# A new order of work on ScalarE and VectorE in a fused state-space and FP4 feed-forward kernel

## The chip, the cores and the metric

The kernel runs on one core of a Trainium2 chip, and the metric is device time in microseconds (us), lower is better. The core has a matrix engine (TensorE, PE in the profile, its weight loads PEld), three engines for elementwise work (VectorE or DVE, ScalarE or ACT, GpSimd or POOL) and a queue for transfers (SyncE or SP). They run side by side, each through its own list of instructions in order, and wait for each other only through semaphores.

## The reference

Two layers, each followed by a residual sum and a layer norm, over x of 32 sequences x 512 steps x 256 features:

```
u = gelu(x @ W_u.T + b_u) * sigmoid(x @ W_g.T + b_g)
s_t = s_{t-1} @ A.T + u_t @ Bm.T ;  y_t = s_t @ Cm.T + D      # scan over the steps
x = layernorm(x + y)
q(v): in blocks of 16 along a row, scale = max|v| / 6, round v/scale to the FP4 grid, times scale
h = silu(q(x) @ q(w_gate).T) * (q(x) @ q(w_up).T)             # 256 -> 704
x = layernorm(x + q(h) @ q(w_down).T)                         # 704 -> 256
```

All is float32 to the outside. The matmuls get float32 accuracy by splitting an operand into a high part (fp32r) and a low part (what the high part lacks), three matmuls for one.

## The kernel before, in words

The first third of the time (scan_block, carry_block) prepares weights and the states; the change does not touch it. The rest is tile_block: 128 tiles of 128 rows x 256 features go through a software pipeline. One **iteration** of the loop does for nine tiles in a row one stage each, named from the middle tile `mid`: `new` (4 ahead: x + y, first norm's sums), `quant` (3 ahead: normalise x, scale it to the grid), `nxt` (1 ahead: transpose the quantised x), `mid` (gate and up matmuls, silu, h), `prev` (1 behind: quantise h), `old` (2 behind: transpose h, down matmul), `late` (3 behind: residual sum) and `done` (4 behind: second norm, store). Eight iterations make a **round**; rounds 3 to 14 are one hardware loop. In every second iteration a tile "projects" (six matmuls of 512 columns that bring y for two tiles), in the others the state takes a half step (six of 256 columns, and an addition on VectorE). I call them projecting tiles and step tiles.

Nothing schedules this at run time: each engine's list stands in the code as one function `iteration`, in the order in which it is written. What stands in it around the change:

- TensorE (L1277): transposes of h blocks 4 and 5, of x, of h blocks 0 to 3 (into PSUM banks HT_B and HT_A); gate, 12 matmuls; the step if any; then L1318 to 1321: for blocks 4 and 5 (256 columns, bank HT_B) and 0 to 3 (512 columns, HT_A) a matmul with minus the identity that takes the rounded high part off the transposed h, so that the bank then holds the low part; projection if any; up, 6 matmuls; down, 17 matmuls, which read `hT_hi` and `hT_lo`. The first of the minus matmuls waits for `hT_hi` (ScalarE) and `xT_lo` (VectorE).
- ScalarE (L1363): waits for the norm factors, copies `hT_hi` of blocks 4 and 5, (S_hi), normalises x (L1383), copies `xT_hi`, `hT_hi` of blocks 0 to 3, takes |h| (L1399), second norm (L1402), `hT_lo` twice (L1408), silu, two sums of squares, |x| (L1433, into the PSUM bank of the step).
- VectorE (L1448): residual sum (L1455), h times its inverse scale (L1461), `xT_lo` (L1467), maximum of x per block (L1470) and scales (L1474, L145), first rounding of h (L135), reciprocal, second rounding of h (L150), x + y (L1494), state step (L1499), h (L1504), maximum of h (L1507), then x's two roundings (L135, L1517) with h's scale between (L145), reciprocal (L1522).
- GpSimd (L1175): x + D (L1182) in projecting tiles, S_lo (L1188) twice a round, grid x times unit (L1193), grid h times unit (L1201, L1205), x times inverse scale (L1211), norm factors (L1222 to 1228).

Of the kernel before, what the change touches and what calls it, by code (L numbers as in the profile page):

```python
# [18 lines left out]
F32 = mybir.dt.float32  # L19
F32R = mybir.dt.float32r  # L20
ACT = mybir.ActivationFunctionType
ALU = mybir.AluOpType
# [913 lines left out]
def tile_block(nc, allocator, sem, bank, w_pair, r_even, ident, Dbc, A2_hi, A2_lo, CC_hi, CC_lo, x_tok,  # L936
               last_state, guT_hi, guT_lo, wdT_hi, wdT_lo, wd_tail, x_rows, out_rows):
    with ExitStack() as stack:
# [101 lines left out]
        hT_rest = sem("hT_rest")  # L1040
        hT_lo_ready = sem("hT_lo_ready")
        minus_ready = sem("minus_ready")
        ffn_ready = sem("ffn_ready")
# [124 lines left out]
        def _(pool):  # L1168
# [6 lines left out]
            def iteration(m, at):  # L1175
# [4 lines left out]
                if new.live and not new.even:  # L1180
                    pool.wait_ge(x_loaded[new.k], 16 * new.m)
                    pool.tensor_tensor(row(new), row(new), Dbc[:, :], ALU.add)\  # L1182
                        .then_inc(x_plus_d, 1)
                if new.live and new.closes is not None:

                    sm, g = new.closes
                    pool.wait_ge(s_new_hi, 2 * sm + g + 1)
                    pool.tensor_tensor(S_lo[:, :, group_cols(g)], local(sm, g), S_hi[:, :, group_cols(g)].bitcast(F32),  # L1188
                                       ALU.subtract).then_inc(s_new_lo, 1)
# [45 lines left out]
        def _(pe):  # L1235
# [41 lines left out]
            def iteration(m, at):  # L1277
                new, nxt, mid, old = (Tile(m, at, n) for n in (AHEAD, 1, 0, -BEHIND))

                if old.live:  # L1280
                    pe.wait_ge(h_q_ready, old.n + 1)
                    pe.wait_ge(h_tail_ready, old.n + 1)

                    need(pe, hT_lo_ready, 2 * old.n)
                    turn(bank[:, HT_B, 0:P], h_q[:, 4 * P:5 * P], True, False)
                    t_ = turn(bank[:, HT_B, P:2 * P], h_q[:, 5 * P:6 * P], False, not nxt.live)
# [26 lines left out]
                if old.live:  # L1313
                    pe.wait_ge(hT_hi_ready, 2 * old.n + 2)
                    if nxt.live:

                        pe.wait_ge(xT_lo_ready, nxt.n + 1)
                    for b, chunks in ((HT_B, slice(4, KCH)), (HT_A, slice(0, 4))):  # L1318
                        part = hT_hi[:, chunks, :].rearrange("p c t -> p (c t)")
                        pe.matmul(bank[:, b, 0:part.shape[1]], minus_ident[:, :], part, start=False, stop=True,  # L1320
                                  skip_group_check=True).then_inc(hT_rest, 1)

# [15 lines left out]
                if old.live:  # L1338
                    pe.wait_ge(hT_lo_ready, 2 * old.n + 2)

                    need(pe, r2_ready, old.n)
                    for c in range(KCH - 1):
                        for i, (a, w) in enumerate(((hT_hi, wdT_hi), (hT_hi, wdT_lo), (hT_lo, wdT_hi))):
                            pe.matmul(bank[:, FFN, 0:DIM], a[:, c, :], w[:, c, :],  # L1344
                                      start=c == 0 and i == 0, stop=False)
                    for a in (hT_hi, hT_lo):
                        mm = pe.matmul(bank[:, FFN, 0:DIM], a[:, KCH - 1, :], wd_tail[:, :],
                                       start=False, stop=a is hT_lo)
                    mm.then_inc(ffn_ready, 1)
# [4 lines left out]
        def _(act):  # L1354
# [8 lines left out]
            def iteration(m, at):  # L1363
# [4 lines left out]
                before = prev.parity  # L1368
                if quant.live or done.live:
                    act.wait_ge(norm_ready, norms)  # L1370
                if old.live:
# [4 lines left out]
                                   ACT.Copy).then_inc(hT_hi_ready, 1)  # L1376
                if new.live and new.closes is not None:
                    sm, g = new.closes
                    act.wait_ge(s_new_ready, 4 * sm + 2 * g + 2)
                    act.activation(S_hi[:, :, group_cols(g)], local(sm, g), ACT.Copy).then_inc(s_new_hi, 1)  # L1380
                if quant.live:

                    act.activation(row(quant), row(quant), ACT.Identity,  # L1383
                                   bias=norm[:, before, 0, 1:2], scale=norm[:, before, 0, 0:1]).then_inc(x1_ready, 1)
                if nxt.live:
# [4 lines left out]
                                   ACT.Copy).then_inc(xT_hi_ready, 1)  # L1390
                if old.live:
                    act.wait_ge(turned_a, old.n + 1)
                    act.activation(hT_hi[:, 0:4, :], bank[:, HT_A, :].rearrange("p (c t) -> p c t", t=P),
                                   ACT.Copy).then_inc(hT_hi_ready, 1)
                if prev.live:
                    act.wait_ge(h_scaled, prev.n + 1)

                    need(act, turned_a, prev.n)
                    act.activation(h_mag, h_of(prev), ACT.Abs, scale=ROUND).then_inc(h_mag_ready, 1)  # L1399
                if done.live:  # L1400

                    act.activation(row(done), row(done), ACT.Identity,  # L1402
                                   bias=norm[:, before, 1, 1:2], scale=norm[:, before, 1, 0:1]).then_inc(out_ready, 1)
                if old.live:
                    for n, (b, chunks) in enumerate(((HT_B, slice(4, KCH)), (HT_A, slice(0, 4)))):
                        act.wait_ge(hT_rest, 2 * old.n + n + 1)
                        part = hT_lo[:, chunks, :].rearrange("p c t -> p (c t)")
                        act.activation(part, bank[:, b, 0:part.shape[1]], ACT.Copy).then_inc(hT_lo_ready, 1)  # L1408
                if mid.live:
# [31 lines left out]
        def _(dve):  # L1441
# [6 lines left out]
            def iteration(m, at):  # L1448

                new, quant, nxt, mid, prev, late = (Tile(m, at, n) for n in (AHEAD, AHEAD - 1, 1, 0, -1, -JOIN))  # L1450
                now = mid.parity
# [6 lines left out]
                if prev.live:  # L1458
# [3 lines left out]
                                             ALU.mult, ALU.mult).then_inc(h_scaled, 1)  # L1462
                if quant.live:
                    dve.wait_ge(x1_ready, quant.n + 1)
                if nxt.live:
                    dve.wait_ge(xT_hi_ready, nxt.n + 1)
                    dve.tensor_tensor(xT_lo[:, nxt.parity], bank[:, HT_B, XT_AT:512].rearrange("p (c t) -> p c t", t=P),  # L1467
                                      xT_hi[:, nxt.parity].bitcast(F32), ALU.subtract).then_inc(xT_lo_ready, 1)
                if quant.live:
                    dve.tensor_reduce(x_amax, blocks16(row(quant)), AX_X, ALU.max, apply_absolute_value=True)\  # L1470
                        .then_inc(x_amax_ready, 1)
                if quant.live:
# [3 lines left out]
                    unit(dve, x_unit[:, quant.parity, :], x_amax, x_scales)  # L1476
                if prev.live:
                    dve.wait_ge(h_mag_ready, prev.n + 1)
                    round_up(dve, h_of(prev), h_mag, h_rounded)
                if quant.live:  # L1480
# [24 lines left out]
                if mid.live:  # L1505
                    dve.wait_ge(h_ready, mid.n + 1)
                    dve.tensor_reduce(h_amax, blocks16(h_of(mid)), AX_X, ALU.max, apply_absolute_value=True)\  # L1507
                        .then_inc(h_amax_ready, 1)
                if quant.live:
                    dve.wait_ge(x_mag_ready, quant.n + 1)  # L1510
                    round_up(dve, x_grid, x_mag, x_rounded)
                if mid.live:
                    dve.wait_ge(h_amax_ready, mid.n + 1)
                    unit(dve, h_unit[:, mid.parity, :], h_amax, h_scales)
                if quant.live:
                    dve.wait_ge(x_rounded, quant.n + 1)
                    dve.scalar_tensor_tensor(x_q[:, quant.parity, :], x_mag, STEP_MIN, x_grid, ALU.max, ALU.subtract,  # L1517
                                             reverse1=True).then_inc(x_grid_ready, 1)
                if mid.live:
# [32 lines left out]
```

## Time and profile before

| what | value |
| --- | --- |
| median of 3 runs | 1550.11 us (1549.83 to 1552.5) |
| the profiled execution, device time | 1550.26 us |
| its span from first to last instruction | 1548.4 us |
| busy: PE, PEld, DVE | 1501.2, 1317.9, 1211.1 us |
| busy: ACT, POOL | 924.6, 685.1 us |
| granted TensorE clock, mean | 0.991 |

The page's busy times cover the whole span; the tile pipeline is the part from about 500 us on, and it is read by windows of one tile or one round. A busy PE is not PE at its peak, since matmuls overlap; there the distance from start to start is what a matmul costs. An instruction's listed duration on VectorE is also longer than the distance to the next one's start, where the next does not need its result.

### The profile page before, as it was taken

Reading aid. Unit: us, or ns where it says so; the run is one execution under the profiler, and the core shown is the slowest. Engines: PE = TensorE matmul, PEld = TensorE weight load, DVE = VectorE, ACT = ScalarE, POOL = GpSimd, SP = SyncE. Lnnn points to the kernel's source line nnn. Section 1 sums busy time; section 2 is a strip of 40 time slices with the busy share of each in tenths; the row PEclk is TensorE's granted clock in tenths of the full one; section 3 lists DMA queues with packets and bytes.
Section 4 is the critical chain, followed back from the end, with each engine's and each line's share of the span. In section 5 each row is a group of like instructions: output and inputs, shape, how many; then the busy total and the mean of one; then the engine's idle time right before and its main releaser. Section 6 shows DMA issues by size and latency. Waiting matters only on the chain.

```text
span 1548.4 us, 29450 instructions
## 1 busy us (share of the span) xinstructions
PE 1501.2 (97%) x8754; PEld 1317.9 (85%) x8754; DVE 1211.1 (78%) x2785; ACT 924.6 (60%) x2094; POOL 685.1 (44%) x1176
## 2 busy tenths in 40 slices
PE   6999999999978999999999999999999999999997
PEld 5788888888866988988989989989988988989886
DVE  3555666665436998999999999999999999999885
ACT  3333333343424776776776776676777777777765
POOL 1001010110005566566556556555665665665663
PEclk9999999999998999999999999999999999999999
DMA  4011111111000000000000000000000000000000
GB/s 148 28 41 41 41 41 41 43 38 55 14 24 1 21 22 28 26 22 27 24 24 24 24 24 24 24 27 21 24 27 20 24 27 22 22 27 24 25 25 25
DMA packets 48928, 46.69 MB, mean 30 GB/s; under 512 B 4336, under 2 KB 48624, under 8 KB 48880
## 3 DMA queue, kind: packets, MB, share of 16 engines
q1 hardware_dynamic: 48192, 45.96, 9.6%
q8 instruction: 25, 0.41, 0.1%
q10 hardware_dynamic: 688, 0.13, 0.1%
q14 instruction: 23, 0.19, 0.0%
HBM read 29.30 MB, written 16.78 MB: 30 GB/s over the span
## 4 chain that ended last, share of the span: by engine, by line
DVE 28%; POOL 16%; issue 14%; ACT 7%; PE 4%; POOLq 0%; DVEq 0%; ACTq 0%; DMA 0%
DVE h_q L150 6%; POOL h_q L1205 5%; POOL x_grid L1211 4%; DVE xT_lo L1467 3%; DVE x_tok L1470 2%; POOL h_q L1201 2%; POOL x_tok L1226 2%; DVE x_grid L135 2%; DVE x_tok L135 2%; ACT bank L1433 2%; DVE x_first L1461 2%; DVE x_tok L1522 2%; DVE x_tok L1474 2%; PE bank L1248 2%; ACT r_even L1383 2%
## 5 line engine op out<-in xcount | busy, mean ns | idle before, releaser
L1248 PE MATMUL bank<-guT_hi,xT_hi 128*128 128x512 f32 (+1 forms) x768 | 299.5, 390 | 0.0
L1248 PE MATMUL bank<-guT_hi,xT_lo 128*128 128x512 f32 (+1 forms) x768 | 287.8, 375 | 0.0
L1248 PE MATMUL bank<-guT_lo,xT_hi 128*128 128x512 f32 (+1 forms) x768 | 286.6, 373 | 0.0
L1201 POOL TENSOR_TENSOR h_q<-h_q,x_tok 128x64 f32<-128x64 f32 x128 | 37.6, 294 | 368.1 <-DVE h_q L150 368.1
L1344 PE MATMUL bank<-wdT_hi,hT_hi 128*128 128x256 f32 x640 | 180.9, 283 | 2.1 <-ACT hT_lo L1408 2.0
L1205 POOL TENSOR_TENSOR h_q<-h_q,x_tok 128x704 f32<-128x704 f32 x128 | 178.4, 1393 | 10.0
L1344 PE MATMUL bank<-wdT_hi,hT_lo 128*128 128x256 f32 x640 | 181.1, 283 | 0.0
L1344 PE MATMUL bank<-wdT_lo,hT_hi 128*128 128x256 f32 x640 | 180.9, 283 | 0.0
L305 POOL TENSOR_TENSOR r_even<-x_tok,Dbc 128x1024 f32 x14 | 33.8, 2413 | 324.5 <-PE bank L340 324.5
L1248 PEld LDWEIGHTS bank<-guT_lo,xT_hi 128*128 128x128 f32 x768 | 145.4, 189 | 21.7
L1248 PEld LDWEIGHTS bank<-guT_hi,xT_lo 128*128 128x128 f32 x768 | 144.5, 188 | 22.1
L494 ACT ACTIVATE u<-bank,bias_u 128x512 f32<-128x512 f32 x64 | 44.2, 690 | 199.2 <-PE bank L320 199.2
L1248 PEld LDWEIGHTS bank<-guT_hi,xT_hi 128*128 128x128 f32 x768 | 145.2, 189 | 18.2
L594 DVE SCALAR_TENSOR_TENSOR u<-gate,u 128x512 f32<-128x512 f32 x64 | 46.5, 727 | 140.3 <-ACT gate L498 140.3
L1360 ACT ACTIVATE squares<-r_even,x_tok 128x256 bf16 (+1 forms) x248 | 128.3, 517 | 31.6 <-DVE r_even L1494 16.7
L1240 PE MATMUL bank<-ident,h_q 128*128 128x128 f32 x768 | 126.8, 275 | 4.4 <-POOL h_q L1205 4.1
L1375 ACT ACTIVATE hT_hi<-bank 128x256 fp32r<-128x256 f32 x128 | 49.4, 386 | 135.0 <-POOL x_tok L1228 129.3
L1408 ACT ACTIVATE hT_lo<-bank 128x256 fp32r<-128x256 f32 (+1 forms) x256 | 111.7, 491 | 30.6 <-PE bank L1320 30.6
L1344 PEld LDWEIGHTS bank<-wdT_hi,hT_hi 128*128 128x128 f32 x640 | 121.7, 190 | 3.4 <-ACT hT_lo L1408 3.4
L1344 PEld LDWEIGHTS bank<-wdT_hi,hT_lo 128*128 128x128 f32 x640 | 122.3, 191 | 0.0
L1344 PEld LDWEIGHTS bank<-wdT_lo,hT_hi 128*128 128x128 f32 x640 | 121.9, 190 | 0.0
L1433 ACT ACTIVATE bank<-x_grid 128x256 f32<-128x256 f32 x128 | 49.6, 388 | 114.2 <-POOL x_grid L1211 114.1
(207 smaller groups left out, 4410.4 us busy)
## 6 DMA issues: line engine op xcount, KB each, us to landing
out_dram<-r_even SPq DMA_DIRECT2D x124, 128.0 KB, 1.7
x_tok<-in_L_attn_x_dram SPq DMA_DIRECT2D x30, 512.0 KB, 3.6
r_even<-in_L_attn_x_dram SPq DMA_DIRECT2D x60, 128.0 KB, 2.1
r_even<-in_L_attn_x_dram SPq DMA_DIRECT2D x2, 512.0 KB, 5.6
w_all<-in_L_ffn_w_down_dram SPq DMA_DIRECT2D x1, 704.0 KB, 7.7
w_all<-in_L_ffn_w_gate_dram SPq DMA_DIRECT2D x1, 640.0 KB, 5.5
w_all<-in_L_ffn_w_up_dram SPq DMA_DIRECT2D x1, 640.0 KB, 6.6
x_first<-in_L_attn_x_dram SPq DMA_DIRECT2D x4, 128.0 KB, 2.1
```

What stands on the lines that cost most here:

```text
L135: dve.scalar_tensor_tensor(grid, mag, STEP_MIN, grid, ALU.max, ALU.add).then_inc(ready, 1)
L150: dve.scalar_tensor_tensor(mag, mag, STEP_MIN, grid, ALU.max, ALU.subtract, reverse1=True).then_inc(ready, 1)
L1201: pool.tensor_tensor(blocks16(h_q[:, INNER:KCH * P]), blocks16(h_mag[:, INNER - KLAST:INNER]), spread(h_unit[:, prev.parity, (INNER - KLAS ...
L1205: pool.tensor_tensor(blocks16(h_mag), blocks16(h_mag), spread(h_unit[:, prev.parity, :], P, INNER), ALU.mult).then_inc(h_q_ready, 1)
L1211: pool.tensor_tensor(blocks16(x_grid), blocks16(row(quant)), spread(x_inv, P, DIM), ALU.mult).then_inc(x_scaled, 1)
L1240: return pe.matmul(out, block, ident[:, :], start=first, stop=last, is_transpose=True)
L1248: mm = pe.matmul(flat[:, a:b], x[:, kh, :], w[:, kh, a:b], start=i == 0, stop=i == len(todo) - 1)
L1344: pe.matmul(bank[:, FFN, 0:DIM], a[:, c, :], w[:, c, :], start=c == 0 and i == 0, stop=False)
L1360: act.activation(squares[:, :], x, ACT.Square, bias=sums[:, now, which:which + 1], scale=-float(DIM), accum_out=var[:, now, which:which + ...
L1375: act.activation(hT_hi[:, 4:KCH, :], bank[:, HT_B, 0:2 * P].rearrange("p (c t) -> p c t", t=P), ACT.Copy).then_inc(hT_hi_ready, 1)
L1408: act.activation(part, bank[:, b, 0:part.shape[1]], ACT.Copy).then_inc(hT_lo_ready, 1)
L1433: act.activation(x_mag, x_grid, ACT.Abs, scale=ROUND).then_inc(x_mag_ready, 1)
```

## The change

Five edits in tile_block, all of them of order and place:

- ScalarE: `hT_hi` of blocks 4 and 5, `xT_hi` and |h| now stand first, ahead of the wait for the norm factors; `hT_hi` of blocks 0 to 3 comes after |h|; the first norm follows; S_hi after it.
- VectorE: x's two roundings are done one iteration later (`rescaled`, 2 ahead), right behind the scaling of h, and next to each other. The first rounding of h stands ahead of x's maximum, the second behind x's reciprocal.
- The low part of h's blocks 4 and 5 is a subtraction on VectorE, out of bank HT_B, and no longer a matmul and a copy. The minus matmul that is left no longer waits for `xT_lo`. A new semaphore tells of the tail's low part.
- GpSimd: S_lo is taken one iteration after S_hi, so in a step tile, where there is no x + D.

```diff
@@ gpsimd
-                if new.live and new.closes is not None:
-                    sm, g = new.closes
+                if quant.live and quant.closes is not None:
+                    sm, g = quant.closes
@@ tensor
                 if old.live:
                     pe.wait_ge(hT_hi_ready, 2 * old.n + 2)
-                    if nxt.live:
-                        pe.wait_ge(xT_lo_ready, nxt.n + 1)
-                    for b, chunks in ((HT_B, slice(4, KCH)), (HT_A, slice(0, 4))):
-                        part = hT_hi[:, chunks, :].rearrange("p c t -> p (c t)")
-                        pe.matmul(bank[:, b, 0:part.shape[1]], minus_ident[:, :], part, start=False, stop=True,
-                                  skip_group_check=True).then_inc(hT_rest, 1)
+                    part = hT_hi[:, 0:4, :].rearrange("p c t -> p (c t)")
+                    pe.matmul(bank[:, HT_A, :], minus_ident[:, :], part, start=False, stop=True,
+                              skip_group_check=True).then_inc(hT_rest, 1)
...
-                    pe.wait_ge(hT_lo_ready, 2 * old.n + 2)
+                    pe.wait_ge(hT_lo_ready, old.n + 1)
+                    pe.wait_ge(hT_tail_lo_ready, old.n + 1)
@@ vector
+                if rescaled.live:
+                    dve.wait_ge(x_mag_ready, rescaled.n + 1)
+                    round_up(dve, x_grid, x_mag, x_rounded)
+                    dve.wait_ge(x_rounded, rescaled.n + 1)
+                    dve.scalar_tensor_tensor(x_q[:, rescaled.parity, :], x_mag, STEP_MIN, x_grid, ALU.max,
+                                             ALU.subtract, reverse1=True).then_inc(x_grid_ready, 1)
...
+                if old.live:
+                    dve.wait_ge(hT_hi_ready, 2 * old.n + 1)
+                    dve.tensor_tensor(hT_lo[:, 4:KCH, :], bank[:, HT_B, 0:2 * P].rearrange("p (c t) -> p c t", t=P),
+                                      hT_hi[:, 4:KCH, :].bitcast(F32), ALU.subtract).then_inc(hT_tail_lo_ready, 1)
```

VectorE before, from the h product of a step tile into the start of the next iteration (x_first and x_tok are h or the small scales; x_grid and x_q belong to x):

```order
L1504 TENSOR_TENSOR x_tok<-bank,x_tok 128x704 [waits ffn_up_ready,silu_ready]
L1507 TENSOR_REDUCE x_tok<-x_tok 128x44 [waits h_ready]
L135 SCALAR_TENSOR_TENSOR x_grid<-bank,x_grid 128x256 [waits x_mag_ready]
L145 TENSOR_SCALAR x_tok<-x_tok 128x44 [waits h_amax_ready]
L1517 SCALAR_TENSOR_TENSOR x_q<-bank,x_grid 128x256 [waits x_rounded]
L1522 RECIPROCAL x_tok<-x_tok 128x44 [waits h_scales]
L1455 SCALAR_TENSOR_TENSOR r_even,x_tok<-bank,r_even 128x256 [waits ffn_ready]
L1461 SCALAR_TENSOR_TENSOR x_tok<-x_tok 128x704 [waits h_inv_ready]
L1467 TENSOR_TENSOR xT_lo<-bank,xT_hi 128x256 [waits xT_hi_ready,x1_ready]
L1470 TENSOR_REDUCE x_tok<-r_even 128x16
L1474 TENSOR_SCALAR x_tok<-x_tok 128x16 [waits x_amax_ready]
L145 TENSOR_SCALAR x_tok<-x_tok 128x16
```

The same place after:

```order
L1513 TENSOR_TENSOR x_tok<-bank,x_tok 128x704 [waits ffn_up_ready,silu_ready]
L1516 TENSOR_REDUCE x_tok<-x_tok 128x44 [waits h_ready]
L145 TENSOR_SCALAR x_tok<-x_tok 128x44 [waits h_amax_ready]
L1524 RECIPROCAL x_tok<-x_tok 128x44 [waits h_scales]
L1454 SCALAR_TENSOR_TENSOR r_even,x_tok<-bank,r_even 128x256 [waits ffn_ready]
L1460 SCALAR_TENSOR_TENSOR x_tok<-x_tok 128x704 [waits h_inv_ready]
L135 SCALAR_TENSOR_TENSOR x_grid<-bank,x_grid 128x256 [waits x_mag_ready]
L1466 SCALAR_TENSOR_TENSOR x_q<-bank,x_grid 128x256 [waits x_rounded]
L1470 TENSOR_TENSOR xT_lo<-bank,xT_hi 128x256 [waits xT_hi_ready]
L135 SCALAR_TENSOR_TENSOR x_tok<-h_q,x_tok 128x704 [waits h_mag_ready]
L1479 TENSOR_TENSOR hT_lo<-bank,hT_hi 128x256 [waits hT_hi_ready,x1_ready]
L1482 TENSOR_REDUCE x_tok<-r_even 128x16
```

The two roundings of x went from behind the maximum of h to behind the scaling of h in the next iteration, a subtraction for hT_lo came in ahead of x's maximum, and the steps of h's scale now stand back to back, each waiting for the one ahead.

ScalarE, a step tile before, from its first instruction to silu:

```order
L1375 ACTIVATE hT_hi<-bank 128x256 [waits ffn_ready,turned_b,norm_ready]
L1383 ACTIVATE r_even<-r_even,x_tok 128x256
L1389 ACTIVATE xT_hi<-bank 128x256 [waits ffn_up_ready,turned_b]
L1393 ACTIVATE hT_hi<-bank 128x512 [waits turned_a]
L1399 ACTIVATE h_q<-x_first 128x704 [waits turned_a,h_scaled]
L1402 ACTIVATE r_even<-r_even,x_tok 128x256
L1408 ACTIVATE hT_lo<-bank 128x256 [waits hT_rest]
L1408 ACTIVATE hT_lo<-bank 128x512 [waits hT_rest]
L1420 ACTIVATE x_tok<-bank 128x704 [waits h_grid_ready,ffn_gate_ready]
```

The same tile after:

```order
L1372 ACTIVATE hT_hi<-bank 128x256 [waits ffn_ready,turned_b]
L1378 ACTIVATE xT_hi<-bank 128x256 [waits ffn_up_ready,turned_b]
L1384 ACTIVATE h_q<-x_first 128x704 [waits turned_a,h_scaled]
L1389 ACTIVATE hT_hi<-bank 128x512 [waits turned_a,norm_ready]
L1393 ACTIVATE r_even<-r_even,x_tok 128x256
L1401 ACTIVATE r_even<-r_even,x_tok 128x256
L1406 ACTIVATE hT_lo<-bank 128x512 [waits hT_rest]
L1418 ACTIVATE x_tok<-bank 128x704 [waits h_grid_ready,ffn_gate_ready]
```

|h| (h_q out of x_first, which waits for VectorE's h_scaled) now stands ahead of the 512-column hT_hi, and one copy of hT_lo is gone.

## Rows read from the trace of the kernel before

**Rows 1.** The page, part 1: busy us, share of the span, instructions.

```profile
PE 1501.2 (97%) x8754; PEld 1317.9 (85%) x8754; DVE 1211.1 (78%) x2785; ACT 924.6 (60%) x2094; POOL 685.1 (44%) x1176
```

**Rows 2.** Windows, us: a step tile, one round, fifteen rounds (columns: first row).

```profile
core 0: us, PE busy (x) PEld busy (x) DVE busy (x) ACT busy (x) POOL busy (x), PEclk, DMA share, GB/s
963.83:971.61 7.78, 7.78 (x54) 7.25 (x53) 7.12 (x20) 5.80 (x14) 3.89 (x9) 1.00 0.05 17
...
963.83:1029.81 65.98, 65.70 (x411) 59.36 (x410) 59.96 (x149) 47.11 (x114) 39.77 (x71) 1.00 0.08 24
...
502.66:1491.10 988.44, 984.31 (x6129) 889.62 (x6127) 896.75 (x2221) 706.26 (x1708) 596.65 (x1047) 1.00 0.08 24
```

**Rows 3.** Waits in that round: who for whom, us, times, longest.

```profile
DVE x_grid L135 <- ACT bank L1433: 3.0, 7, 0.6
```

**Rows 4.** Source L1320, the minus matmuls: idle ahead of them (us, times).

```profile
  ACT hT_hi L1393: 30.1, 63
  DVE xT_lo L1467: 3.9, 13
```

**Rows 5.** Timeline, TensorE in a step tile: start, us, line, names.

```profile
1001.25 0.28 PE L1257 MATMUL bank<-S_hi,A_lo 128*128 128x256 f32 x1
1001.37 0.52 PE L1320 MATMUL bank<-hT_hi,minus_ident 128*128 128x256 f32 x2
```

**Rows 6.** Timeline, VectorE, one step tile without idle time in it.

```profile
998.50 0.42 DVE L1522 RECIPROCAL x_tok<-x_tok 128x44 f32<-128x44 f32 x1
998.83 0.36 DVE L1455 SCALAR_TENSOR_TENSOR r_even<-bank,r_even 128x256 f32 x1
...
999.12 0.91 DVE L1461 SCALAR_TENSOR_TENSOR x_first<-x_first,x_tok 128x704 f32<-128x704 f32 x1
999.95 0.41 DVE L1467 TENSOR_TENSOR xT_lo<-bank,xT_hi 128x256 fp32r<-128x256 f32 x1
1000.29 0.41 DVE L1470 TENSOR_REDUCE x_tok<-r_even 128x16 f32 x1
1000.73 0.17 DVE L1474 TENSOR_SCALAR x_tok<-x_tok 128x16 f32<-128x16 f32 x1
1000.81 0.17 DVE L145 TENSOR_SCALAR x_tok<-x_tok 128x16 f32<-128x16 f32 x1
1000.98 0.89 DVE L135 SCALAR_TENSOR_TENSOR x_first<-h_q,x_first 128x704 f32<-128x704 f32 x1
...
1001.95 0.85 DVE L150 SCALAR_TENSOR_TENSOR h_q<-h_q,x_first 128x704 f32<-128x704 f32 x1
1002.72 0.42 DVE L1494 SCALAR_TENSOR_TENSOR r_even<-bank,r_even 128x256 f32 x1
...
1003.39 0.88 DVE L1504 TENSOR_TENSOR x_tok<-bank,x_tok 128x704 f32<-128x704 f32 x1
1004.31 0.89 DVE L1507 TENSOR_REDUCE x_tok<-x_tok 128x44 f32<-128x704 f32 x1
```

**Rows 7.** Timeline, GpSimd in a projecting tile: x + D, then x times unit.

```profile
973.71 0.74 POOL L1182 TENSOR_TENSOR r_even<-r_even,Dbc 128x256 f32 x1 [0.36 <-issue]
974.40 1.27 POOL L1193 TENSOR_TENSOR x_q<-x_q,x_tok 128x256 f32<-128x256 f32 x1
```

**Rows 8.** Timeline, VectorE at the same time: the scaling of h.

```profile
974.04 1.16 DVE L1461 SCALAR_TENSOR_TENSOR x_tok<-x_tok 128x704 f32<-128x704 f32 x1
```

**Rows 9.** Timeline, VectorE in another projecting tile: x's scale.

```profile
992.37 0.64 DVE L1474 TENSOR_SCALAR x_tok<-x_tok 128x16 f32<-128x16 f32 x1
```

**Rows 10.** Timeline, GpSimd at the same time: x times unit.

```profile
992.36 0.62 POOL L1193 TENSOR_TENSOR x_q<-x_q,x_tok 128x256 f32<-128x256 f32 x1
```

**Rows 11.** Timeline, GpSimd in the tile of rows 6.

```profile
1002.88 0.30 POOL L1201 TENSOR_TENSOR h_q<-h_q,x_tok 128x64 f32<-128x64 f32 x1 [3.59 <-DVE h_q L150]
...
1004.60 0.62 POOL L1211 TENSOR_TENSOR x_grid<-r_even,x_tok 128x256 f32<-128x256 f32 x1
```

**Rows 12.** Timeline, ScalarE in the tile of rows 6: hT_hi, then |h|.

```profile
999.67 0.60 ACT L1393 ACTIVATE hT_hi<-bank 128x512 fp32r<-128x512 f32 x1
1000.15 0.80 ACT L1399 ACTIVATE h_q<-x_first 128x704 f32<-128x704 f32 x1
```

More of the change, by code:

```diff
@@ L1041, in tile_block @@
         hT_lo_ready = sem("hT_lo_ready")
+        hT_tail_lo_ready = sem("hT_tail_lo_ready")
         minus_ready = sem("minus_ready")
@@ L1282, in iteration @@
                     pe.wait_ge(h_tail_ready, old.n + 1)
-                    need(pe, hT_lo_ready, 2 * old.n)
+                    need(pe, hT_lo_ready, old.n)
+                    need(pe, hT_tail_lo_ready, old.n)
                     turn(bank[:, HT_B, 0:P], h_q[:, 4 * P:5 * P], True, False)
@@ L1368, in iteration @@
                 before = prev.parity
-                if quant.live or done.live:
-                    act.wait_ge(norm_ready, norms)
                 if old.live:
@@ L1376, in iteration @@
                                    ACT.Copy).then_inc(hT_hi_ready, 1)
[L1377 to L1384, printed above, removed]
                 if nxt.live:
@@ L1390, in iteration @@
                                    ACT.Copy).then_inc(xT_hi_ready, 1)
+                if prev.live:
+                    act.wait_ge(h_scaled, prev.n + 1)
+                    need(act, turned_a, prev.n)
+                    act.activation(h_mag, h_of(prev), ACT.Abs, scale=ROUND).then_inc(h_mag_ready, 1)
+                if quant.live or done.live:
+                    act.wait_ge(norm_ready, norms)
                 if old.live:
@@ L1394, in iteration @@
                                    ACT.Copy).then_inc(hT_hi_ready, 1)
[L1395 to L1399, printed above, removed]
+                if quant.live:
+                    act.activation(row(quant), row(quant), ACT.Identity,
+                                   bias=norm[:, before, 0, 1:2], scale=norm[:, before, 0, 0:1]).then_inc(x1_ready, 1)
+                if new.live and new.closes is not None:
+                    sm, g = new.closes
+                    act.wait_ge(s_new_ready, 4 * sm + 2 * g + 2)
+                    act.activation(S_hi[:, :, group_cols(g)], local(sm, g), ACT.Copy).then_inc(s_new_hi, 1)
                 if done.live:
@@ L1404, in iteration @@
                 if old.live:
[L1405 to L1408, printed above, removed]
+                    act.wait_ge(hT_rest, old.n + 1)
+                    part = hT_lo[:, 0:4, :].rearrange("p c t -> p (c t)")
+                    act.activation(part, bank[:, HT_A, :], ACT.Copy).then_inc(hT_lo_ready, 1)
                 if mid.live:
@@ L1448, in iteration @@
             def iteration(m, at):
-                new, quant, nxt, mid, prev, late = (Tile(m, at, n) for n in (AHEAD, AHEAD - 1, 1, 0, -1, -JOIN))
+                new, quant, rescaled, nxt, mid, prev, old, late = (Tile(m, at, n) for n in (
+                    AHEAD, AHEAD - 1, AHEAD - 2, 1, 0, -1, -BEHIND, -JOIN))
                 now = mid.parity
@@ L1462, in iteration @@
                                              ALU.mult, ALU.mult).then_inc(h_scaled, 1)
-                if quant.live:
-                    dve.wait_ge(x1_ready, quant.n + 1)
+                if rescaled.live:
[4 more added lines that the diff above has]
+                                             ALU.subtract, reverse1=True).then_inc(x_grid_ready, 1)
                 if nxt.live:
@@ L1468, in iteration @@
                                       xT_hi[:, nxt.parity].bitcast(F32), ALU.subtract).then_inc(xT_lo_ready, 1)
+                if prev.live:
+                    dve.wait_ge(h_mag_ready, prev.n + 1)
+                    round_up(dve, h_of(prev), h_mag, h_rounded)
+                if quant.live:
+                    dve.wait_ge(x1_ready, quant.n + 1)
+                if old.live:
+                    dve.wait_ge(hT_hi_ready, 2 * old.n + 1)
+                    dve.tensor_tensor(hT_lo[:, 4:KCH, :], bank[:, HT_B, 0:2 * P].rearrange("p (c t) -> p c t", t=P),
+                                      hT_hi[:, 4:KCH, :].bitcast(F32), ALU.subtract).then_inc(hT_tail_lo_ready, 1)
                 if quant.live:
@@ L1476, in iteration @@
                     unit(dve, x_unit[:, quant.parity, :], x_amax, x_scales)
-                if prev.live:
-                    dve.wait_ge(h_mag_ready, prev.n + 1)
-                    round_up(dve, h_of(prev), h_mag, h_rounded)
                 if quant.live:
@@ L1508, in iteration @@
                         .then_inc(h_amax_ready, 1)
-                if quant.live:
-                    dve.wait_ge(x_mag_ready, quant.n + 1)
-                    round_up(dve, x_grid, x_mag, x_rounded)
                 if mid.live:
@@ L1514, in iteration @@
                     unit(dve, h_unit[:, mid.parity, :], h_amax, h_scales)
[L1515 to L1518, printed above, removed]
                 if mid.live:
```

## The prediction

> **What bounds the kernel now.** I read the page's busy times first [rows 1]: PE 97%, but a busy PE overlaps itself, so that number does not tell whether TensorE or VectorE sets the pace. Then windows over the tile pipeline [rows 2]: one round of eight tiles takes 65.98 us, and fifteen rounds 988.44 (65.9 each), so nearly two thirds of the span repeat one round and a saving is worked out there. In the round PE is busy without a gap to speak of and VectorE 59.96 of 65.98. Third, how tight each is. TensorE: a step tile takes 7.78 us with PE busy for all of it [rows 2]; the waits in front of the minus matmuls come to 30.1 + 3.9 us [rows 4], 2.1 a round. So TensorE bounds the round, with a little waiting in projecting tiles, and would need about 63.9 us of it. VectorE has 6.0 us a round in which it is idle, and some in which it is busy but held (below): of the idle time 3.0 is the wait for |x| [rows 3]. The two engines are close, and the change takes from one and gives to the other; so the round is reckoned for both.
>
> **TensorE's side.** Away goes one matmul of 256 columns a tile. It costs the distance between starts, 1001.25 to 1001.37, 0.12 us [rows 5]: 0.96 a round. With the 2.1 us of waits gone as well the round could come to 62.9 us. That is the most TensorE can give.
>
> **VectorE's side.** I take the starts of a clean step tile [rows 6] and rebuild the new list. Pieces that stay as they are: residual sum and scaling of h 1.12 (998.83 to 999.95), xT_lo 0.34, x's maximum 0.44, scale 0.08, from h's first rounding to x + y 1.74, x + y and step 0.67, h 0.92, last reciprocal 0.33; sum 5.64. What a step costs when the next one needs its result is also there: the maximum lasts 0.41 and the next starts after 0.44, h lasts 0.88 and the next starts after 0.92, so duration plus about 0.035; an independent next starts 0.08 ahead of the end (0.42 becomes 0.34). The new list puts four such pairs side by side that other work stood between before. New pieces: first rounding of x 0.46 (dependent), second 0.34, the low part of h's tail 0.34 (as xT_lo, same shape and sources), x's unit into its reciprocal 0.21, maximum of h into its scale 0.92, that into its reciprocal 0.21; sum 2.48. A step tile is thus **8.12 us**, a projecting one, without the state step's 0.34, **7.78**; a round 63.6 if nothing holds VectorE. The waits that filled the old round are covered: |x| is ready an iteration ahead, |h| starts once h is scaled (0.29 + 0.91 = 1.20 us after the residual sum) and lasts 0.80 [rows 12], so it is ready at about 2.05, and VectorE, with x's roundings in between, comes to it at 2.26.
>
> **Where GpSimd and VectorE collide.** Two places in the trace show it. In a projecting tile h's scaling was issued at 974.04 [rows 8] while x + D ran from 973.71 to 974.45 [rows 7], and took 1.16 where it takes 0.91 [rows 6]. In another, x's scale, 0.17 long when free [rows 6], took 0.64 [rows 9], issued at 992.37 under an x_q product listed until 992.98 [rows 10]. In both the hold is the overlap less about 0.15 (0.41 gave 0.25, 0.61 gave 0.47). And x_q, issued under h's scaling, took 1.27 [rows 7] for 0.62: the second one waits. The Trainium skill has this as a rule, in "SBUF — State Buffer", section "Who interferes with whom": a VectorE instruction with two SBUF inputs, or in a two-port mode, shares a port with GpSimd, and whoever issues second is blocked until the first is through. The rows agree but for the 0.15 us at the end.
>
> Now the new order. x_q starts on GpSimd when x's second rounding ends, with 0.08 of latency (h's rounding ends at 1002.80, GpSimd starts at 1002.88 [rows 6, 11]). Counted from that rounding's start, x_q runs from 0.50 to 1.12; h's first rounding, which reads h and |h| from SBUF, is issued at 0.34 + 0.34 = 0.68. Overlap 0.44, hold **0.30** a tile: bounds 0 (x_q does not hold it) and 0.44 (held to the listed end); I take 0.30 because both measured holds have that 0.15 less. A second one: x_grid on GpSimd starts 2.65 after h's second rounding (1001.95 to 1004.60) and lasts 0.62 [rows 6, 11]. h's scale, a tensor_scalar like the one of [rows 9], comes 0.77 + 0.34 + 0.92 + 0.92 = 2.95 after that rounding in a projecting tile: overlap 0.32, hold **0.18**. In a step tile it is 0.34 later and free. Third, S_lo (two of four step tiles) now starts when h's scaling lets GpSimd go; I estimate that it covers h's first rounding by 0.26 at its end, hold 0.12, and x_q then waits behind the rounding (bounds 0 and 0.4, by where S_lo starts). Gone are the holds of [rows 8, 9], which are not in the 5.64.
>
> **The sum.** Projecting tile 7.78 + 0.30 + 0.18 = 8.26; step tile 8.12 + 0.30 = 8.42, with S_lo 8.24. A round: 4 x 8.26 + 2 x 8.42 + 2 x 8.24 = **66.36 us** against 65.98: 0.38 more. VectorE is the bound then and TensorE waits for it. Fifteen rounds: +5.7. In the last six tiles there is no new x, VectorE has time, and TensorE's 0.12 a tile and a few waits come off: -1. Against the profiled execution's own 1550.26 (span 1548.4; the median is 1550.11, the same): +4.7, **1555.0 us**. GpSimd (39.77 busy of 65.98) and ScalarE (47.11, which loses a copy) [rows 2] have room. The moves of xT_hi and hT_hi to the front of ScalarE's list cost nothing and gain nothing here, since VectorE no longer has idle time for them to fill.
>
> **Rivals.**
> (a) x_q and h's rounding do not collide. Then VectorE would need 63.6 a round, and TensorE sets the tempo through |h|: the minus matmul of blocks 0 to 3 waits for hT_hi, which now stands behind |h|. |h| starts 1.23 after the residual sum, hT_hi about 0.68 later and lasts 0.60 [rows 12], so the matmul starts at about 2.66 with landing. Behind it 14 x 0.12 + 6 x 0.165 us of matmuls (seven of 512, six of 352 columns, by [rows 5]) and 0.3 to land: up is there at 5.63, while VectorE reaches h in a projecting tile at 5.41 without the hold and at 5.71 with it. So 0.22 of wait in four tiles, 64.5 a round: 1550.3 - 15 x 1.48 - 1 = 1527. Against it: three holds of that sort in the rows.
> (b) Slower still: that same chain through |h|. With the hold VectorE is only 0.08 behind up. If the minus matmul starts 0.3 later than I reckon (the norm's factors late, |h| late), VectorE waits in each projecting tile; 0.2 to 0.3 a tile, 4 x 0.25 x 15 = +15, of which the 0.18 hold hides some: about 1564. It decides from 0.1 us of delay.
> (c) Neither collisions nor the chain through |h| matter, and the round comes down to VectorE's clean 63.6, close to TensorE's 62.9: 1550.3 - 15 x 2.38 - 1 = 1514. The Trainium skill ("Perfetto Trace Analysis", section "Identifying the Most-Contended Engine") says to improve the engine with the highest occupancy first, which here is TensorE, and this is what it would give. The sum above does not use it. Against it: the same holds as against (a), and the 0.22 of wait reckoned there.
> (d) The holds last to the listed end of the other instruction, 0.15 more on ten places a round: +1.4 a round, 1576. That is the skill's port rule to the letter; the two measured holds speak against it.
>
> **The numbers.** Forecast case 0.50 (1546 to 1563; the terms of 0.035 and the S_lo bounds make +-0.5 a round), (a) 0.22, (b) 0.15, (c) 0.05, (d) 0.08. A difference of under 0.2%, 3.1 us, can't be told from none. The forecast case splits 0.27 slower, 0.18 same, 0.05 faster. Slower 0.27 + 0.15 + 0.08 = 0.50, same 0.18, faster 0.05 + 0.22 + 0.05 = 0.32. The range takes in the forecast case, (a) and (b), and leaves (c) and (d) out: 1526 to 1567. The forecast case and (b) alone, the side on which most of the chance lies, would be 1546 to 1567.
>
> **What would show it.** Right: no idle time on VectorE inside a round; h's first rounding at 1.19 instead of 0.89 us in six of eight tiles, h's scale at 0.35 in projecting tiles; TensorE waiting at the head of a tile for GpSimd's h_q; 66.4 a round. Wrong: h's first rounding at 0.89 (case a); VectorE idle ahead of h, released by PE (b); no PE wait at a tile's head (c).

## The result: 0.8% slower, and the profile after

| | before | after |
| --- | --- | --- |
| median | 1549.97 us (1549.33 to 1552.5, 4 runs) | 1563.53 us (1560.72 to 1564.33, 4 runs) |
| profiled execution, its span | 1550.26, 1548.4 us | 1560.72, 1558.9 us |
| ratio, 95% interval | | 1.0081 [1.0064, 1.0099] |

The page of after, part 1 (as [rows 1]): VectorE gains 78 us, ScalarE loses 31, TensorE 8.

```profile
PE 1493.6 (96%) x8626; PEld 1303.3 (84%) x8626; DVE 1288.9 (83%) x2913; ACT 893.5 (57%) x1966; POOL 720.1 (46%) x1176
```

Windows of after, as [rows 2]: the first round of the tile pipeline, the round that answers to the one of [rows 2], the last six tiles.

```profile
core 0: us, PE busy (x) PEld busy (x) DVE busy (x) ACT busy (x) POOL busy (x), PEclk, DMA share, GB/s
501.60:570.87 69.27, 66.01 (x402) 58.38 (x401) 64.57 (x157) 45.02 (x104) 42.06 (x68) 1.00 0.07 22
970.28:1036.78 66.50, 65.29 (x403) 58.46 (x401) 64.63 (x157) 45.11 (x106) 42.02 (x71) 1.00 0.07 24
...
1502.39:1547.91 45.52, 41.03 (x249) 37.05 (x250) 37.76 (x79) 26.02 (x58) 23.09 (x47) 0.95 0.05 18
```

The same three stretches before (the middle one is in [rows 2] already):

```profile
502.67:567.74 65.07, 65.07 (x410) 59.38 (x409) 58.83 (x149) 47.06 (x112) 38.57 (x66) 1.00 0.07 23
...
1491.09:1537.51 46.42, 42.54 (x257) 36.95 (x256) 34.81 (x73) 26.94 (x64) 24.37 (x46) 0.97 0.05 18
```

A round goes from 65.98 to 66.50, the first one from 65.07 to 69.27, the last six tiles from 46.42 to 45.52. The timeline of VectorE in after, a step tile (from one scaling of h, L1460, to the next) and the steps around it; compare [rows 6]:

```profile
987.27 0.33 DVE L145 TENSOR_SCALAR x_tok<-x_tok 128x44 f32<-128x44 f32 x1
...
988.26 0.89 DVE L1460 SCALAR_TENSOR_TENSOR x_first<-x_first,x_tok 128x704 f32<-128x704 f32 x1
989.07 0.42 DVE L135 SCALAR_TENSOR_TENSOR x_grid<-bank,x_grid 128x256 f32<-128x256 f32 x1
989.52 0.42 DVE L1466 SCALAR_TENSOR_TENSOR x_q<-bank,x_grid 128x256 f32<-128x256 f32 x1
989.86 0.41 DVE L1470 TENSOR_TENSOR xT_lo<-bank,xT_hi 128x256 fp32r<-128x256 f32 x1
990.19 1.20 DVE L135 SCALAR_TENSOR_TENSOR x_first<-h_q,x_first 128x704 f32<-128x704 f32 x1
991.32 0.41 DVE L1479 TENSOR_TENSOR hT_lo<-bank,hT_hi 128x256 fp32r<-128x256 f32 x1
...
996.65 0.89 DVE L1460 SCALAR_TENSOR_TENSOR x_tok<-x_tok 128x704 f32<-128x704 f32 x1
...
1004.89 0.89 DVE L1460 SCALAR_TENSOR_TENSOR x_first<-x_first,x_tok 128x704 f32<-128x704 f32 x1
```

GpSimd in that tile, x times its unit:

```profile
990.02 0.62 POOL L1194 TENSOR_TENSOR x_q<-x_q,x_tok 128x256 f32<-128x256 f32 x1 [0.81 <-DVE x_q L1466]
```

x_q runs from 990.02 to 990.64, h's first rounding is issued at 990.19 and takes 1.20 instead of 0.89: an overlap of 0.45 holds it 0.31. The step tile takes 8.39 us, the projecting one behind it 8.24. VectorE's waits in nine rounds, first the largest of before, then all of after, and what TensorE's transposes (L1241) waited for in the whole run of after ("issue" is time in which an engine waits for nothing that the profile shows):

```profile
DVE x_grid L135 <- ACT bank L1433: 26.3, 59, 0.6
```

```profile
DVE r_even L1454 <- issue: 2.3, 10, 0.2
```

```profile
  POOL h_q L1206: 54.5, 116
```

In these rounds VectorE's list of waits names no engine any more; the 26.3 us that it had waited for |x| before are gone. TensorE now waits at the head of a tile for GpSimd's h_q, 54.5 us in all, where it had waited 9.8 before.

### The profile page after: what moved, and what is told of

It is laid out like the page before. It is cut to its first block, busy times and chain, and to the rows that moved or that the text cites. A ratio compares the mean times of both kernels' runs of the same rounds, so it can differ in the third digit from the quotient of the medians.

```text
span 1558.9 us, 29032 instructions
## 1 busy us (share of the span) xinstructions
PE 1493.6 (96%) x8626; PEld 1303.3 (84%) x8626; DVE 1288.9 (83%) x2913; ACT 893.5 (57%) x1966; POOL 720.1 (46%) x1176
## 4 chain that ended last, share of the span: by engine, by line
DVE 32%; PE 27%; issue 5%; POOL 4%; ACT 2%; DVEq 0%; ACTq 0%; DMA 0%; POOLq 0%
PE bank L1249 13%; DVE x_tok L1516 4%; PE bank L1241 4%; PE bank L1267 4%; PE bank L1343 3%; POOL h_q L1206 3%; DVE h_q L150 3%; DVE x_tok L1513 2%; DVE x_tok L1460 2%; DVE x_tok L135 2%; DVE x_first L135 2%; DVE x_tok L145 2%; DVE x_q L1466 2%; DVE x_first L1513 2%; DVE x_first L1460 2%
## 5 line engine op out<-in xcount | busy, mean ns | idle before, releaser
L1241 PE MATMUL bank<-ident,h_q 128*128 128x128 f32 x768 | 130.1, 279 | 24.1 <-POOL h_q L1206 24.1
L1241 PEld LDWEIGHTS bank<-ident,h_q 128*128 128x128 f32 x768 | 87.4, 142 | 36.9 <-POOL h_q L1206 30.4
L1194 POOL TENSOR_TENSOR x_q<-x_q,x_tok 128x256 f32<-128x256 f32 x128 | 99.1, 774 | 39.4 <-DVE x_q L1466 33.8
```

What stands on the lines that cost most here:

```text
L1194: pool.tensor_tensor(blocks16(x_q[:, rescaled.parity, :]), blocks16(x_q[:, rescaled.parity, :]), spread(x_unit[:, rescaled.parity, :], P, ...
L1241: return pe.matmul(out, block, ident[:, :], start=first, stop=last, is_transpose=True)
```

## The experiments

Lengths of the round that answers to [rows 2], and of the first round, by windows:

| kernel | median us | round us | first round us |
| --- | --- | --- | --- |
| before | 1549.97 | 65.98 | 65.07 |
| after | 1563.53 | 66.50 | 69.27 |
| e_xq | 1543.89 | 65.27 | 67.76 |
| e_xqsmall | 1542.40 | 65.35 | |
| e_xq_act | 1533.71 | 64.62 | |
| e_xq_early2 | 1543.60 | 65.31 | 67.35 |
| e_all | 1532.59 | 64.66 | 67.49 |
| e_early | 1562.39 | 66.53 | 68.96 |
| e_act | 1561.65 | 66.57 | |
| e_tailpe | 1544.74 | 65.40 | |
| e_xq_act_tailpe | 1541.27 | 65.18 | |
| e_tailonly | 1569.86 | 67.45 | |
| e_slo | 1594.55 | 68.70 | |
| e_xlate | 1691.05 | 75.46 | |

**Is it x_q that holds h's rounding?** One kernel moves it, another shortens it in its place and leaves 240 of the 256 columns of x_q without their unit.

```diff
                     pool.wait_ge(x_grid_ready, rescaled.n + 1)
+                    if prev.live:
+                        pool.wait_ge(h_rounded, prev.n + 1)      # e_xq
-                    pool.tensor_tensor(blocks16(x_q[:, rescaled.parity, :]), ...      # e_xqsmall
+                    pool.tensor_tensor(blocks16(x_q[:, rescaled.parity, 0:16]), ...
```

> The changed kernel, but GpSimd starts x times its unit (x_q) only once h's first rounding on VectorE has ended. Theory (GpSimd's x_q holds h's first rounding by 0.30 us in each tile): the rounding goes from 1.20 to 0.89 us, VectorE's round from 66.5 to about 64.1, and the time to 1563.5 - 14 x 2.4 = about 1530; if TensorE's own chain then sets the pace (rival a of the prediction), 64.5 to 65 a round, 1537 to 1543. Rival (the hold only moves to whatever VectorE runs 0.9 us later, the low part of h's tail or x's maximum): those rows grow by about 0.3 us each tile and the time stays within 1560 to 1567.

> The changed kernel in its own order, but GpSimd multiplies only the first 16 of x_q's 256 columns by their unit (the rest of x stays unscaled, so the output is not the reference's). Theory (x_q in its place holds h's first rounding because both read SBUF in that moment): with x_q some 0.1 us long the rounding falls from 1.20 to about 0.89 us with nothing moved, and the round from 66.5 to about 64.9 to 65.3; 1538 to 1545. Rival (the rounding is long because it is issued right behind xT_lo or waits for |h|, and the gain of moving x_q came from elsewhere): rounding stays at 1.20, time 1560 to 1565.

Both give the same, 1.3% less than after; e_xq, at 0.9958 [0.9944, 0.9972] of before, beats both kernels. First h's first rounding in a projecting tile of e_xqsmall, then a projecting tile of e_xq, all engines (L1251 is the last up matmul, L1505 x + y, L1515 h):

```profile
975.22 0.88 DVE L135 SCALAR_TENSOR_TENSOR x_tok<-h_q,x_tok 128x704 f32<-128x704 f32 x1
```

```profile
990.98 0.88 DVE L135 SCALAR_TENSOR_TENSOR x_tok<-h_q,x_tok 128x704 f32<-128x704 f32 x1
...
991.15 0.59 ACT L1395 ACTIVATE r_even<-r_even,x_tok  x1
...
991.88 0.42 DVE L1481 TENSOR_TENSOR hT_lo<-bank,hT_hi 128x256 fp32r<-128x256 f32 x1
991.94 0.62 POOL L1196 TENSOR_TENSOR x_q<-x_q,x_tok 128x256 f32<-128x256 f32 x1 [1.25 <-DVE x_tok L135]
992.22 0.41 DVE L1484 TENSOR_REDUCE x_tok<-r_even 128x16 f32 x1
...
993.87 0.41 DVE L1505 SCALAR_TENSOR_TENSOR r_even<-bank,r_even 128x256 f32 x1
993.89 0.33 PE L1251 MATMUL bank<-guT_hi,xT_lo 128*128 128x384 f32 x1
...
994.34 0.89 DVE L1515 TENSOR_TENSOR x_first<-bank,x_first 128x704 f32<-128x704 f32 x1
```

The rounding is at 0.88 in both kernels, and in e_xq x_q now runs under the low part of h's tail and x's maximum without holding either (0.42 and 0.41). The first reads one input from PSUM, the second has one input. The Trainium skill ("SBUF — State Buffer", section "Who interferes with whom") says just that of instructions with at most one SBUF input, outside the two-port modes, and of tensor_reduce; these rows agree. But the round came to 65.27, not 64.1.

**What is late once the hold is gone?** Two short waits show in these rows, neither of them in VectorE's list of waits. In the row at 991.88 the low part starts 0.90 after the rounding, though it does not need it. Ahead of it VectorE's list waits for x1, the normalised x (ScalarE's L1395, until 991.74), which stands behind |h| and hT_hi. And h starts 0.47 after x + y, where it starts 0.34 after it in a projecting tile of after (1001.67 to 1002.01): up's last matmul ends only at 994.22. The next edit is made for the first of the two.

```diff
+                if old.live:                       # e_xq_act, ScalarE: ahead of |h| again
+                    act.wait_ge(turned_a, old.n + 1)
+                    act.activation(hT_hi[:, 0:4, :], ...).then_inc(hT_hi_ready, 1)
+                if quant.live or done.live:
+                    act.wait_ge(norm_ready, norms)
                 if prev.live:
                     act.wait_ge(h_scaled, prev.n + 1)
...                                                # behind |h| the same five lines go
```

> The kernel of e_xq, but on ScalarE the copy hT_hi of blocks 0 to 3 stands ahead of |h| again (the wait for the norm's factors stands ahead of |h|). ScalarE is idle 0.72 us there until h is scaled, and hT_hi takes 0.58, so |h| should hardly be later, and x1, which follows, 0.4 to 0.6 earlier. Theory (after the hold is gone, the low part of h's tail waits on VectorE for x1, so that it starts at the end of h's first rounding instead of 0.08 ahead of it, and h in projecting tiles waits 0.08 for up): 0.1 less in most tiles, 65.3 to about 64.5 a round, 1543.9 - 14 x 0.8 = about 1533. Rival (VectorE's list itself sets 65.3, or |h| comes later by what hT_hi takes): 1543 or, with 0.1 to 0.2 more a tile, 1555 to 1565.

> The changed kernel, and only ScalarE's order put back at one place: hT_hi of blocks 0 to 3 ahead of |h| (the wait for the norm's factors ahead of |h|), the same edit that took 65.3 to 64.6 us a round in e_xq_act. Theory (while x_q holds h's first rounding, VectorE comes to every later step after its input is there, so that what ScalarE delivers earlier is worth nothing): round 66.5 as it was, 1560 to 1565. Rival (ScalarE's new order costs the changed kernel the same 0.7 a round on its own): 65.8 a round, about 1553.

On top of e_xq it saves another 10 us: 0.9885 [0.9861, 0.9909] of before. Timeline of e_xq_act, a projecting tile:

```profile
988.11 0.58 ACT L1395 ACTIVATE r_even<-r_even,x_tok  x1
988.36 0.88 DVE L135 SCALAR_TENSOR_TENSOR x_tok<-h_q,x_tok 128x704 f32<-128x704 f32 x1
989.16 0.42 DVE L1481 TENSOR_TENSOR hT_lo<-bank,hT_hi 128x256 fp32r<-128x256 f32 x1
```

x1 now starts 0.25 ahead of the rounding instead of 0.17 behind it, and the low part comes 0.80 behind the rounding, 0.10 sooner; the whole round is 0.65 shorter. The wait for up stays (h 0.51 after x + y in this tile, 991.14 to 991.65, with up's last matmul until 991.54). On the changed kernel itself the same edit hardly changes the time (1561.65; round 66.57): VectorE, held by x_q, comes so late that what ScalarE brings earlier is worth nothing.

**What does the low part on VectorE cost?** Alone on the kernel before, and taken back out of after and of e_xq_act:

```diff
+                if old.live:                       # e_tailonly: before + this, and TensorE's and ScalarE's part of it
+                    dve.wait_ge(hT_hi_ready, 2 * old.n + 1)
+                    dve.tensor_tensor(hT_lo[:, 4:KCH, :], ..., ALU.subtract).then_inc(hT_tail_lo_ready, 1)
                 if quant.live:
                     dve.tensor_reduce(x_amax, ...
```

> The kernel before, and of the change only the low part of h's last two blocks on VectorE, ahead of x's maximum; the order of all else is that of before. Theory (VectorE's list sets the pace in projecting tiles, TensorE in step tiles): projecting tiles get up to 0.34 us longer and step tiles 0.12 shorter until VectorE binds there too, 66.0 + 4 x 0.34 - 4 x 0.12 = 66.9 a round, about 1562; between 1550 (the 0.34 lies in VectorE's waits for |x|, 3.0 us a round) and 1566. Rival (TensorE alone is the bound): 0.96 less a round, 1536.

> The changed kernel with the low part of h's last two blocks made by TensorE's minus matmul and a ScalarE copy again, as before the change; VectorE has in its place one tensor_scalar of one column (to carry a wait). Theory (the 0.34 us a tile of the low part is on VectorE's list, which sets the pace): VectorE's list 66.5 - 8 x (0.34 - 0.08) = 64.4 a round; TensorE, 0.96 a round up again, then sets it at 64.9 plus some waits: 65 to 65.7, 1543 to 1551. Rival (TensorE waits for hT_hi, which stands behind |h|, as soon as it is the bound): 66 or more a round, 1556 or more.

> The kernel of e_xq_act with the same edit as e_tailpe. Theory (without the hold TensorE and VectorE are so close that TensorE's 0.96 a round makes it the bound): 65.1 to 65.7 a round against 64.6, 1541 to 1549, so that there the low part on VectorE pays. Rival (VectorE's list alone sets the pace there too): 64.6 - 2.1 = 62.5 a round, 1504 to 1515.

On the kernel before it costs 1.3% (1.0132 [1.011, 1.0155]), more than forecast: VectorE's waits for |x| do not take it up, they grow. Its waits in nine rounds of e_tailonly (before: 26.3 us, 59 times):

```profile
DVE x_grid L135 <- ACT bank L1431: 47.7, 71, 0.8
```

|x| comes from GpSimd's x_grid, which follows h_q, which follows h's second rounding: work put ahead of that rounding delays |x| as well. Taken out of after, it gives 18.8 us back, and the kernel is 0.9953 [0.9936, 0.997] of before. In e_xq_act it is the other way: taking it out costs 7.6 us, and VectorE waits for TensorE (nine rounds of e_xq_act_tailpe):

```profile
DVE x_first L1514 <- PE bank L1250: 15.6, 37, 0.5
```

So the low part on VectorE pays only where VectorE has been freed first.

**Do x's roundings and S_lo have to move?**

```diff
-                if rescaled.live:                  # e_xlate: the two roundings, for `quant`, at the end again
-                    dve.wait_ge(x_mag_ready, rescaled.n + 1)
...
-                if quant.live and quant.closes is not None:
+                if new.live and new.closes is not None:      # e_slo
```

> The changed kernel, but x's two roundings stand at the end of VectorE's tile again, between h's maximum, its scale and the reciprocal, as before the change; all else of the change stays. Theory (it is the move of x's roundings that puts x_q under h's first rounding, and that leaves dependent steps side by side): h's first rounding 0.89 instead of 1.20, the scale and the reciprocal of h 0.08 to 0.1 less each, 8 x (0.30 + 0.1) = 3.2 a round, if |x| comes in time; 1563.5 - 14 x 3.2 = 1519 if TensorE allows it, or 1530 to 1540 with VectorE waiting for |x| again as in the kernel before (3.0 us a round). Rival (the move of x's roundings hardly matters, the added low part on VectorE does): 1558 to 1565.

> The changed kernel, but GpSimd forms S_lo in the same tile as ScalarE forms S_hi, as in the kernel before, ahead of x_q. Theory (in the new order S_hi comes late in ScalarE's tile, at some 4.0 to 4.6 us of it, so GpSimd waits for it, x_q follows it and both fall on h's second rounding and push h_q back): two tiles a round lose the hold of h's first rounding, 0.30, and get 0.3 to 0.7 on the second; the two tiles that S_lo left have x_q's 0.30 instead of 0.12: 0.4 to 1.2 a round more, 1569 to 1580. Rival (GpSimd has room, the place of S_lo is of no matter): 1560 to 1566.

e_xlate missed by far: 1691 instead of 1519 to 1565. VectorE's waits in its eight rounds:

```profile
DVE x_grid L135 <- ACT bank L1431: 38.2, 64, 0.7
DVE x_tok L135 <- ACT h_q L1384: 16.8, 31, 0.6
DVE x_first L135 <- ACT h_q L1384: 16.8, 32, 0.5
```

In the new order h's second rounding stands late, so |x| is late by the chain above, in every tile; and with nothing between the scaling of h and its rounding, |h| is waited for too. So the rest of the change needs the move of x's roundings; the move by itself, on the kernel before, was not tried. e_slo also cost more than expected (1.0272 [1.0255, 1.029]). Timeline of GpSimd and VectorE in one of its tiles:

```profile
813.75 1.30 POOL L1189 TENSOR_TENSOR S_lo<-w_pair,S_hi 128x512 fp32r<-128x512 f32 x1 [1.74 <-ACT S_hi L1398]
813.97 1.10 DVE L1486 TENSOR_SCALAR x_tok<-x_tok 128x16 f32<-128x16 f32 x1
...
815.00 0.63 POOL L1194 TENSOR_TENSOR x_q<-x_q,x_tok 128x256 f32<-128x256 f32 x1
...
815.35 1.03 DVE L150 SCALAR_TENSOR_TENSOR h_q<-h_q,x_tok 128x704 f32<-128x704 f32 x1
```

S_lo waits for S_hi and then falls on x's scale, which takes 1.10 instead of 0.17: an overlap of 1.08, a hold of 0.93. Over the steady rounds x's scale takes 0.41 in the mean instead of 0.17, which is 1.9 of the 2.2 us that a round grows. I had looked for the hold on the second rounding only (0.20 here).

**Why is the first round so long?** The first twelve tiles have one buffer for h, so silu waits for the second rounding of the tile before. Waits from 520 to 580 us, in after and then before:

```profile
ACT x_tok L1418 <- DVE h_q L150: 9.0, 7, 1.5
...
DVE x_tok L1513 <- ACT x_tok L1418: 2.5, 7, 0.5
```

```profile
ACT x_tok L1420 <- DVE h_q L150: 3.2, 5, 1.0
DVE x_tok L1504 <- ACT x_tok L1420: 2.8, 7, 0.6
```

ScalarE waits three times as long; VectorE's own wait is no longer than before. But before, TensorE was busy for all of its first round (65.07 of 65.07), so that VectorE had time for it; after, VectorE sets the pace.

```diff
+                if prev.live and prev.fixed and prev.n < 3 * GROUPS:     # e_early: both roundings behind xT_lo
...
+                    dve.wait_ge(h_rounded, prev.n + 1)                   # e_xq_early2: this one behind the tail's low part
+                    round_back(dve, h_of(prev), h_mag, h_grid_ready)
```

> The changed kernel, but in the first twelve tiles VectorE rounds h twice right behind the low part of x, ahead of the low part of h's tail and of x's maximum; the rest as it is. Theory (those tiles have one buffer of h, so that ScalarE's silu of a tile has to wait for the second rounding of the tile before, which the new order put later): the first round of tiles goes from 69.3 to between 65.1 and 67.5 us, the time from 1563.5 to 1559 to 1562. Rival (the first tiles are longer only because VectorE's list is): first round stays at 69 or over, time 1563 to 1565, since the two roundings then stand side by side.

> The kernel of e_xq, but in the first twelve tiles h's second rounding stands right behind the low part of h's tail, ahead of x's maximum (not next to h's first rounding, on which it depends), and GpSimd multiplies x_q there only behind it. Theory (in those tiles VectorE waits for silu, which waits for h's second rounding, 0.2 to 0.6 us a tile; in e_early that wait went and the two roundings side by side and a hold of h's scale gave it back): first round 67.8 to about 65.5 us, time about 1541 to 1542. Rival (nothing left to gain there, VectorE's list sets 67.8): 1543 to 1545.

VectorE's waits for silu went in both, but the first round only from 69.27 to 68.96 and from 67.76 to 67.35, and the times hardly moved (1562.39, 1543.60). My theory held in part: the wait was real, but the new order put holds in its place. VectorE's groups in the first round, h with its wait for silu and h's scale in after, then the same two in e_early:

```profile
L1513 DVE TENSOR_TENSOR x_tok<-bank,x_tok 128x704 f32<-128x704 f32 x8 | 7.1, 891 | 3.0 <-ACT x_tok L1418 3.0
...
L145 DVE TENSOR_SCALAR x_tok<-x_tok 128x44 f32<-128x44 f32 x8 | 1.5, 186 | 0.3
```

```profile
L1519 DVE TENSOR_TENSOR x_tok<-bank,x_tok 128x704 f32<-128x704 f32 x8 | 7.1, 883 | 0.0
L145 DVE TENSOR_SCALAR x_tok<-x_tok 128x44 f32<-128x44 f32 x8 | 3.5, 436 | 0.3
```

Of the 3.0 us of waiting, h's scale takes 2.0 back: GpSimd's x_grid now runs beside it and holds it (in one tile x_grid from 557.30 for 0.62, h's scale issued at 557.48 for 0.48). Timeline of e_xq_early2, where x_q had come behind the second rounding:

```profile
550.65 0.62 POOL L1197 TENSOR_TENSOR x_q<-x_q,x_tok 128x256 f32<-128x256 f32 x1 [2.45 <-DVE h_q L150]
550.87 0.43 DVE L1492 TENSOR_SCALAR x_tok<-x_tok 128x16 f32<-128x16 f32 x1
```

There the hold is on x's scale, 0.26 in a tile. What an order without either would give there was not tried. Both edits of e_xq_act and e_xq_early2 together:

> e_xq with both of the edits of e_xq_act and e_xq_early2. If both theories hold: about 1531, faster than either kernel by over 1%. If neither does: 1543 to 1546, as e_xq; with |h| late, 1553 to 1563.

1532.59 us, 0.9883 [0.9864, 0.9902] of before: the best kernel here, and hardly different from e_xq_act.

## Why the prediction held in the round and was short at the start

The median, 1563.53, lies in the range of 1526 to 1567, which is wide: it takes in (a) and (b) as well. It is 8.5 above the forecast of 1555.0, half a us outside the forecast case's own 1546 to 1563, and on (b)'s 1564. That last is chance, as the rows show none of (b)'s wait.

- **The round** was forecast at 66.36 and took 66.50. Its terms, by the rows above: projecting tile 8.26, measured 8.24; step tile 8.42, measured 8.39; with S_lo 8.24, measured 8.21 (1004.89 to 1013.10). The hold of h's first rounding 0.30, measured 0.31, and shown by e_xq and e_xqsmall; under S_lo 0.12, measured 0.13 (1.02 instead of 0.89); h's scale at 0.35, measured 0.33 to 0.37. The term that was missing is the end of the hardware loop: once a round VectorE waits 0.2 us for issue ahead of the residual sum, a wait that the trace of before doesn't list, and that tile takes 8.57 (971.46 to 980.03) instead of 8.21. So the closeness is in part luck: 0.36 was left out, and the tiles together came out 0.2 shorter than forecast.
- **The sum over the run** failed at one step, "0.38 more ... Fifteen rounds: +5.7": it took every round for the steady one. The first round costs 4.20 more than before: 0.52 as any round, 0.91 because before ran this one faster than its steady one (65.07, TensorE busy throughout), and 2.77 because after runs it slower than its own, with VectorE waiting for silu (3.0 us in it). The thirteen rounds behind it cost 6.8 (864.92 us from 570.87 to 1435.79, against 858.10), the last full one 1.35, the drain -0.90, and the pipeline starts 1.07 earlier: 10.4, where the profiled executions differ by 10.46 and the forecast was 4.7. The median of after lies another 2.8 above its profiled execution; no trace here shows where.
- **The drain** was forecast at -1 and gave -0.90.
- **"The moves of xT_hi and hT_hi ... cost nothing"** held for hT_hi in the changed kernel (e_act) and is false for the kernel without the hold, where hT_hi behind |h| costs 10 us. The move of xT_hi was not tried by itself.
- **TensorE's side** was put too low, at 63.9 us a round without its waits and 62.9 with one matmul less a tile. In e_xq_act_tailpe, with both minus matmuls in every tile, VectorE waits for TensorE, TensorE's list of waits names no engine in nine rounds, and the round takes 65.18. Less the 0.96 of one matmul a tile, that is an estimate of 64.2, above the 63.6 that (c) needs. The forecast did not hang on it, since VectorE was the bound there.
- **Rivals.** (a), no collision, fell by the 1.20. Without the hold its chain does come: the wait for up in projecting tiles, forecast at 0.22, is 0.13 in the rows of e_xq and 0.17 in those of e_xq_act. But e_xq at 65.27 also waits for x1, which (a) did not name, and e_xq_act, whose 64.62 is near (a)'s 64.5, has ScalarE's older order at that place; so the price was right by luck as well. (b) did not come: no wait of VectorE for PE in the round. (d) fell: holds were the overlap less 0.08 to 0.15 in four more places (0.45 to 0.31, 1.08 to 0.93, 0.40 to 0.26, 0.28 to 0.20).
- (c) fell: the round did not come down, and TensorE waits at a tile's head. It came with the rule of the Trainium skill ("Perfetto Trace Analysis", section "Identifying the Most-Contended Engine") that the engine with the highest occupancy is improved first. The same section says that for TensorE the busy time of matmuls is not a good measure, and to judge it by its share of peak flops and by the busy time of weight loads. By weight loads the round of [rows 2] has 59.36 for TensorE and 59.96 for VectorE, which is ahead by a little. Runs e_tailonly and e_tailpe agree: work from TensorE to VectorE made the kernel before 1.3% slower, and with that work back on TensorE the changed kernel became 18.8 us faster.

## What to carry to other kernels

Before work goes from a nearly full engine to another nearly full one, take out what holds the receiver: here one wait on GpSimd turned the change from 0.8% slower into 0.4% faster, and a copy in another place on ScalarE into 1.1% faster. Find the holds as overlaps of GpSimd with instructions on VectorE that read two inputs from SBUF, or with tensor_scalar, and put GpSimd's work beside ones that, as here, take an input from PSUM, or beside a tensor_reduce. Sum start-up, steady rounds and drain apart, since a tile with fewer buffers has other chains than the steady one.

## What I had not expected of the hardware

VectorE's tensor_scalar of 16 columns, 0.17 us long, took 0.64 under x_q's 0.62 [rows 9, 10] and 1.10 under the 1.30 of S_lo on GpSimd: the hold grew with what was left of the other instruction, and a short instruction was held like a long one. In e_xq a subtraction with one input in PSUM and a reduction ran beside x_q at 0.42 and 0.41, with no hold at all.
